# The first two of eight additions into K on GpSimd: the feature stage of a metaformer layer with a deformable convolution

## The chip, the cores and the metric

The kernel runs on one core of a Trainium2 chip. The metric is the device time of one execution in microseconds. Before the change three runs gave 4802.49, 4813.44 and 4825.44; the median is 4813.44.

## The reference, cut to what matters

The whole program is one layer on x of shape (8, 256, 64, 64) in float32: a channel norm, a deformable 3x3 convolution with a residual, then a routed mixture of eight experts with a residual. The change lies in the part that turns the predicted offsets and masks into weights:

```python
v = xh @ vp_w.T + vp_b                       # values
om = depthwise3x3(x) @ om_w.T + om_b         # per pixel and group: 18 offsets, 9 masks
# bilinear sample of v at 9 shifted points, times the mask, summed over the points
out = einsum('nglpc,nglp->nglc', acc, m)
```

Where all offsets stay within one pixel, each of the nine points touches a 3x3 patch around its place, with a weight that is a product of a weight in x (times the mask) and one in y. The nine patches lie in a 5x5 window. So for each pixel and each of the eight groups the kernel computes 25 weights, K, and a later stage applies them to the values.

## The kernel before, in words

The layer runs as stages one behind the other: features (conv_features), deform, route, experts, combine. Only the feature stage is touched. It takes an image (8 of them) in NCH = 8 chunks of N = 512 pixels, 64 chunks in all. A chunk is 4 tiles of 128 pixels with 8 groups, so TG = 32 pairs of tile and group stand along the free dimension of a 128-partition tile.

The stage is a software pipeline. Each engine walks the same list of steps, and in a step it works on several chunks at once: chunk s - lag for each part, with lags NORM = -1, VALUE = 0, DIAG = 7, CONV = 8, OFFSETS = 9, WEIGHTS = 10, SUMS = 11, SPLIT = 12, LOWEST = 13. The order within a step is written out by hand for each engine; between engines there are only semaphores. There is no planner.

What each engine does in a step:

- TensorE: variance sums (L380) and values (L386) of a new chunk, the mean (L393), offsets (L366, L370), the transposes of K into psK (L401), the transposes of the normed input (L412), and two of the nine taps of the depthwise convolution (L420).
- VectorE: the other seven taps for the two halves of the channels, 14 instructions `conv(u)` with u = 0 to 13 (L458). Between them stand other instructions: the reciprocal of the deviation (L505) after u = 3, four instructions that write the values VS (L467) after u = 5 to 8, and the additions into K (L482) after u = 9 to 13, five of the eight. Then come the subtraction of the mean from X (L514), the last three additions, KS = psK less its bfloat16 part (L521), and the weighing of x weights by the mask into MTX (L493).
- ScalarE: the x and y weights TENT from the offsets (L279 to L284), copies out of PSUM (L264, L290, L299), the square (L306), and the second bfloat16 part of K (L309), which it rounds from KS.
- GpSimd, in the order of its queue: the third bfloat16 part (L330), from KS and the second; then for the chunk in SUMS the product of MTX and y weights straight into K (L336) and the three products RM (L343, k = 0, 1, 2); then the clearing of K for the chunk behind it (L347), which waits for the transposes that read that buffer last.
- SyncE issues the loads and stores.

Eight additions sum the remaining eight taps' products from RM into K. Each adds a 3x3 patch to a window of K that is shifted by one row or column, so neighbours overlap, and each waits for the one before it by the semaphore k_add. Addition m = 0 also waits for k_first (L336) and for all three RM products (rm_done). TensorE's transposes wait for all eight (k_add at 8q + 8). K and TENT have two buffers, MTX and RM one. The order of VectorE's queue around the additions is:

```python
for u in range(DWN):
    conv(i, e, s, u)
    ...
    if u >= DWN - 5:
        add(i, e, s, u - (DWN - 5))
```

In the last steps of the stage (drain) there are no taps, and VectorE runs the weighing of the mask ahead of the additions.

Of the kernel before, what the change touches and what calls it, by code (L numbers as in the profile page):

```python
# [13 lines left out]
ALU = mybir.AluOpType  # L14
# [21 lines left out]
def conv_features(nc, x, dw_w, dw_b, om_w, om_b, vp_w, vp_b, ident_d, mean_d, turn_d,  # L36
# [16 lines left out]
    ZB = 2048  # L53
    LR = HW // C // NCH
    XM = W // (C // H)
    PE_TAPS = (0, 1)
    DVE_TAPS = tuple(t for t in range(9) if t not in PE_TAPS)
    DWN = KC * len(DVE_TAPS)
    with ExitStack() as ctx:
        def sb(name, shape, dt=F32):  # L60
            return ctx.enter_context(nc.sbuf_tensor(name, shape, dt))
# [4 lines left out]
        def sem(name):  # L66
            return ctx.enter_context(nc.semaphore(name))
# [8 lines left out]
        dwb_col = sb("dwb_col", [P, KC, P])  # L76
        dw_diag = sb("dw_diag", [P, len(PE_TAPS), KC, P])
        om_sb = sb("om_sb", [P, KC, OM])
# [19 lines left out]
        RM = sb("RM", [P, 3, TG, 3, PT])  # L98
        K = sb("K", [P, 2, TG, TAPP])
# [18 lines left out]
        tent_step, tent_done, mtx_done, rm_done = sem("tent_step"), sem("tent_done"), sem("mtx_done"), sem("rm_done")  # L118
        k_clr, k_first, k_add, tr_mm = sem("k_clr"), sem("k_first"), sem("k_add"), sem("tr_mm")
# [10 lines left out]
        def stage(i, e, s, lag):  # L130

            d, c = divmod(s - lag, NCH)
            if isinstance(i, int) and not 0 <= i + d < B:
                return []
            return [(i + d, c, (i + d) * NCH + c, (e + d) % 2)]
# [15 lines left out]
        def reach(eng, which, count):  # L151
            if not isinstance(count, int) or count > 0:
                eng.wait_ge(which, count)
# [4 lines left out]
        def stores(n, c, each):  # L158
            return n * (each * NCH // 2) + each * (c // 2)

        def value_rows(c):

            parts = []
            for r in range(2):
                rows = [HALO + RC * c + 2 * t + r for t in range(NT)]
                for by in range(NBY):
                    held = [t for t in range(NT) if 0 <= rows[t] - BH * by < RH]
                    if held:
                        parts.append((r, by, held[0], len(held), rows[held[0]] - BH * by))
            return parts  # L170

        def value_stores(n, c):

            before = [16 * len(value_rows(k)) for k in range(c % 2, NCH, 2)]
            return n * sum(before) + sum(before[:c // 2])

        @block.sync
        def _(sp):
# [36 lines left out]
        def _(act):  # L215
            act.wait_ge(zeroed, ZEROS)
            act.wait_ge(const_in, CONSTS)
            for t, tap in enumerate(PE_TAPS):
                for h in range(KC):
# [47 lines left out]
            def step(i, e, s):  # L267
# [24 lines left out]
                for n, c, q, par in stage(i, e, s, VALUE):  # L292
# [4 lines left out]
                    for t in range(NT):  # L297
                        dst = XL[:, par, t % KC, 1:1 + H, 1:1 + W].rearrange("p y (k m) -> p y k m", m=XM)
                        last = nc.scalar.activation(dst[:, :, :, LR * c + t // KC],  # L299
# [14 lines left out]
        @block.gpsimd  # L314
        def _(pool):
            nc.gpsimd.memset(omb_sb[:], 0.0).then_inc(zeroed, 1)
            nc.gpsimd.memset(dwb_col[:], 0.0).then_inc(zeroed, 1)
            nc.gpsimd.memset(ones[:], 1.0).then_inc(zeroed, 1)
            nc.gpsimd.memset(minus[:], -1.0).then_inc(zeroed, 1)
            nc.gpsimd.memset(eps[:], 1e-6).then_inc(zeroed, 1)  # L320
            nc.gpsimd.memset(room[:], 0.0).then_inc(zeroed, 1)
            nc.gpsimd.memset(zero[:], 0.0).then_inc(zeroed, 1)
            for k in range(2):
                nc.gpsimd.memset(XL[:, k, :, 0:H + 2:H + 1, :], 0.0).then_inc(zeroed, 1)
                nc.gpsimd.memset(XL[:, k, :, 1:H + 1, 0:W + 2:W + 1], 0.0).then_inc(zeroed, 1)

            def step(i, e, s):
                for n, c, q, par in stage(i, e, s, LOWEST):
                    pool.wait_ge(ks_mid, q + 1)
                    nc.gpsimd.tensor_tensor(KB[:, c % 2, 2], KS[:], KB[:, c % 2, 1], ALU.subtract).then_inc(ks_ready, 1)  # L330
                for n, c, q, par in stage(i, e, s, SUMS):
                    pool.wait_ge(mtx_done, q + 1)
                    ty = TENT[:, c % 2, :, :, 1::2].rearrange("p j t q -> p t j q")
                    pool.wait_ge(k_clr, q + 1)
                    kk = K[:, c % 2, :, 0:15].rearrange("p t (v u) -> p t u v", u=5)[:, :, 0:3]
                    nc.gpsimd.tensor_tensor(kk, MTX[:, :, 0].rearrange("p t (a b) -> p t a b", a=3),  # L336
                                            ty[:, :, 0].rearrange("p t (a b) -> p t a b", a=3), ALU.mult) \
                        .then_inc(k_first, 1)
                    reach(pool, k_add, 8 * q)
                    for k in range(3):  # L340
                        first = 1 if k == 0 else 0
                        mtx = MTX[:, :, k, :].unsqueeze(2).broadcast_to([P, TG, 3 - first, PT])
                        nc.gpsimd.tensor_tensor(RM[:, k, :, first:], mtx, ty[:, :, first:], ALU.mult).then_inc(rm_done, 1)  # L343
                for n, c, q, par in stage(i, e, s, WEIGHTS):
                    reach(pool, tr_mm, q - 1)
                    pool.sem_inc(passed, 1)
                    nc.gpsimd.memset(K[:, c % 2], 0.0).then_inc(k_clr, 1)  # L347

            stream(pool, step)

        @block.tensor
        def _(pe):
# [22 lines left out]
            def step(i, e, s):  # L375
# [39 lines left out]
                for n, c, q, par in stage(i, e, s, DIAG):  # L415
                    pe.wait_ge(xl_done, n * NCH + NCH)
                    for h in range(KC):
                        reach(pe, dw_step, q * DWN + h - 1)
                        for k, t in enumerate(PE_TAPS):
                            last = nc.tensor.matmul(  # L420
                                psF[:, h], dw_diag[:, k, h],
                                XL[:, par, h, RC * c + t // 3:RC * c + t // 3 + RC, t % 3:t % 3 + W],
                                start=(k == 0), stop=(k == len(PE_TAPS) - 1))
                        last.then_inc(diag_mm, 1)
# [4 lines left out]
        def _(dve):  # L429
# [41 lines left out]

            def add(i, e, s, m):
                for n, c, q, par in stage(i, e, s, SUMS):
                    j, k = divmod(m + 1, 3)
                    if m == 0:
                        dve.wait_ge(k_first, q + 1)
                        dve.wait_ge(rm_done, 3 * q + 3)
                    else:
                        dve.wait_ge(k_add, q * 8 + m)
                    at = 5 * k + j  # L480
                    kk = K[:, c % 2, :, at:at + 15].rearrange("p t (v u) -> p t v u", u=5)[:, :, :, 0:3]
                    nc.vector.tensor_tensor(kk, kk, RM[:, j, :, k].rearrange("p t (a b) -> p t b a", a=3),  # L482
                                            ALU.add).then_inc(k_add, 1)

            def weights(i, e, s):
                for n, c, q, par in stage(i, e, s, WEIGHTS):
# [8 lines left out]
            def step(i, e, s):  # L495
                drain = isinstance(i, int) and i > B
                if drain:
                    weights(i, e, s)
                for u in range(DWN):
                    conv(i, e, s, u)  # L500
                    if u == 3:
                        for n, c, q, par in stage(i, e, s, VALUE):
                            dve.wait_ge(std_done, q + 1)
                            reach(dve, xl_done, q - 1)
                            nc.vector.reciprocal(RSTD[:, c % 2], STD[:]).then_inc(rstd_done, 1)  # L505
                    if 5 <= u < 5 + NT:
                        value(i, e, s, u - 5)
                    if u >= DWN - 5:
                        add(i, e, s, u - (DWN - 5))
                for n, c, q, par in stage(i, e, s, NORM):  # L510
                    dve.wait_ge(x_in[c % 2], stores(n, c, 16) + 16)
                    dve.wait_ge(mean_done, q + 1)
                    xs = X[:, c % 2]
                    nc.vector.tensor_tensor(xs, xs, psM[:].unsqueeze(1).broadcast_to([P, KC, N]), ALU.subtract) \  # L514
                        .then_inc(sub_done, 1)
                for m in range(5, 8):
                    add(i, e, s, m)
                for n, c, q, par in stage(i, e, s, SPLIT):
                    dve.wait_ge(ks_high, q + 1)
                    reach(dve, ks_ready, q)  # L520
                    nc.vector.tensor_tensor(KS[:], psK[:], KB[:, c % 2, 0], ALU.subtract).then_inc(rest, 1)  # L521
                if not drain:
                    weights(i, e, s)

            stream(dve, step)


# [1338 lines left out]
```

## Time and profile before

| what | value |
|---|---|
| median of three runs | 4813.44 us |
| the profiled execution's own time | 4821.38 us |
| its span in the trace | 4819.8 us |
| feature stage | start to about 1360 us |
| VectorE busy over the span | 2769.4 us (57%) |
| GpSimd busy over the span | 1306.7 us (27%) |
| TensorE busy over the span | 3883.2 us (81%) |
| additions into K (L482), mean of one | 475 ns, 512 of them |

The shares over the span mix five stages with different limits, so the stage is to be read by itself. In a row of a timeline the first number is the start, the second the time from the start of the first to the end of the last instruction of the row, and a bracket at the end gives the idle time of that engine before it and what ended it.

### The profile page before, as it was taken

What the parts mean: (1) busy time and instruction counts of PE and PEld (TensorE: products, weight loads), DVE (VectorE), ACT (ScalarE), POOL (GpSimd) and SP (SyncE); (2) the same over time, 40 slices, a digit from 0 to 9 for tenths busy, and PEclk for the clock granted to TensorE, in tenths of its full rate; (3) what the DMA queues carried; (4) which work ended last, traced back from release to release, by engine and by line L of the source; (5) the groups of instructions that cost most, each with busy time, mean ns of one, the idle gap of its engine ahead of it and who ended that gap; (6) DMA issues with size and microseconds to landing.
All of it is one profiled execution on the core that took longest, in us unless ns stands there. A gap on an engine that the chain in (4) does not pass through costs nothing. (4 is left out here: it accounts for less than half of the span.)

```text
span 4819.8 us, 96678 instructions
## 1 busy us (share of the span) xinstructions
PE 3883.2 (81%) x33202; PEld 3242.4 (67%) x33202; DVE 2769.4 (57%) x5709; ACT 2157.8 (45%) x3576; POOL 1306.7 (27%) x1237
## 2 busy tenths in 40 slices
PE   7898899897538787787776599999999999996233
PEld 5666666665336555565666589999999999995222
DVE  1799999999724333334666755555555555553222
ACT  2355455554312222221222266666666666664222
POOL 0255455555521111111554400000000000002565
PEclk7999999999757777777555599999999999997555
DMA  4566666664268888885444353444444444444787
GB/s 126 148 182 178 185 189 186 180 184 149 72 168 231 222 227 222 240 224 150 140 139 135 122 174 136 143 156 137 137 154 145 136 146 153 136 141 138 242 251 243
DMA packets 546189, 815.38 MB, mean 169 GB/s; under 512 B 53969, under 2 KB 401758, under 8 KB 540350
## 3 DMA queue, kind: packets, MB, share of 16 engines
q1 hardware_dynamic: 446462, 518.24, 36.5%
q0 software_dynamic: 54000, 171.49, 10.6%
q10 hardware_dynamic: 45408, 121.58, 8.3%
q8 instruction: 177, 2.90, 0.3%
q14 instruction: 142, 1.16, 0.1%
HBM read 491.39 MB, written 319.75 MB: 168 GB/s over the span
## 5 line engine op out<-in xcount | busy, mean ns | idle before, releaser
L1567 DVE TENSOR_TENSOR h_split<-HM,h_split 128x512 fp32r<-128x512 f32 x568 | 386.8, 691 | 481.3 <-ACT h_split L1532 481.3
L1470 PE MATMUL psY<-w_split,h_split 128*128 128x256 f32 x2272 | 634.1, 279 | 0.0
L1550 ACT ACTIVATE HM<-psH,b_sb 128x512 f32<-128x512 f32 x568 | 390.6, 688 | 533.5 <-PE psH L1472 533.5
L1471 PE MATMUL psY<-w_split,h_split 128*128 128x256 f32 x2272 | 628.0, 276 | 0.0
L1472 PE MATMUL psY<-w_split,h_split 128*128 128x256 f32 x2272 | 627.8, 276 | 0.0
L458 DVE SCALAR_TENSOR_TENSOR psF<-XL,dw_sb,psF 128x512 f32<-128x512 f32 x768 | 546.6, 747 | 15.8 <-PE psF L420 14.6
L1457 POOL DMA_DIRECT2D ye<-Y x71 | 54.1, 762 | 1564.5 <-DVE Y L1594 1519.6
L1470 PE MATMUL psH<-x_split,w_split 128*128 128x512 f32 x1136 | 442.0, 389 | 8.6 <-DVE w_split L1567 8.6
L1472 PE MATMUL psH<-x_split,w_split 128*128 128x512 f32 x1136 | 448.2, 395 | 0.0
L1471 PE MATMUL psH<-x_split,w_split 128*128 128x512 f32 x1136 | 445.8, 392 | 0.0
L1471 PEld LDWEIGHTS psY<-w_split,h_split 128*128 128x128 f32 x2272 | 426.9, 188 | 0.0
L1470 PEld LDWEIGHTS psY<-w_split,h_split 128*128 128x128 f32 x2272 | 426.8, 188 | 0.0
L1472 PEld LDWEIGHTS psY<-w_split,h_split 128*128 128x128 f32 x2272 | 426.6, 188 | 0.0
L420 PE MATMUL psF<-XL,dw_diag 128*128 128x512 f32 x512 | 286.7, 712 | 145.5 <-DVE F L458 136.5
L343 POOL TENSOR_TENSOR RM<-MTX,TENT 128x864 f32<-128x864 f32 (+1 forms) x192 | 372.2, 1970 | 0.0
L809 PE MATMUL psD<-A,V 120*32 120x48 f32 (+1 forms) x11264 | 221.2, 241 | 170.5 <-issue 127.9
L1716 PE MATMUL p_psT<-p_ident,YG 128*128 128x128 f32 x512 | 126.0, 427 | 280.9 <-DVEq L1760 280.9
L685 DVE COPY A<-psA 120x384 f32<-120x384 f32 (+2 forms) x384 | 188.1, 510 | 276.8 <-PE psA L792 270.1
L1532 ACT ACTIVATE h_split<-HM 128x512 fp32r<-128x512 f32 x568 | 345.5, 621 | 0.0
L1567 DVE TENSOR_TENSOR w_split<-w_sb,w_split 128x2048 fp32r<-128x2048 f32 x142 | 319.1, 2289 | 44.5 <-ACT w_split L1538 44.5
L809 PEld LDWEIGHTS psD<-A,V 120*32 120x32 f32 x11264 | 185.2, 135 | 230.9 <-issue 213.8
L1204 POOL DMA_INDIRECT xe<-XT,IDX x256 | 246.6, 963 | 246.1 <-ACT XT L1185 109.5
(177 smaller groups left out, 7946.5 us busy)
## 6 DMA issues: line engine op xcount, KB each, us to landing
w_sb<-in_w SPq DMA_DIRECT2D x142, 1024.0 KB, 8.1
V<-v_blk SPq DMA_DIRECT2D x704, 120.0 KB, 5.2
taps_t<-KB SPq DMA_DIRECT2D x128, 384.0 KB, 3.4
xe<-zero ACTq DMA_DIRECT2D x40, 1024.0 KB
p_XR<-xe SPq DMA_DIRECT2D x71, 512.0 KB, 4.3
ye<-Y POOLq DMA_DIRECT2D x71, 512.0 KB, 4.4
X<-in_x SPq DMA_DIRECT2D x64, 512.0 KB, 5.3
XC<-x SPq DMA_DIRECT2D x64, 512.0 KB, 4.1
```

The costliest lines, as they stand in the source:

```text
L343: nc.gpsimd.tensor_tensor(RM[:, k, :, first:], mtx, ty[:, :, first:], ALU.mult).then_inc(rm_done, 1)
L420: last = nc.tensor.matmul(psF[:, h], dw_diag[:, k, h], XL[:, par, h, RC * c + t // 3:RC * c + t // 3 + RC, t % 3:t % 3 + W], start=(k == 0 ...
L458: nc.vector.scalar_tensor_tensor(out, src, dw_sb[:, h, t:t + 1], acc, ALU.mult, ALU.add) \
L685: nc.vector.tensor_copy(dst, src).then_inc(a_out[1], 1)
L809: last = nc.tensor.matmul(psD[CG * g:CG * (g + 1), r % 2, NPOS * bx:NPOS * bx + size], V[:, s % 2, k, P * h + CG * g:P * h + CG * (g + 1)] ...
L1204: pool.indirect_dma_start(out=xe, out_offset=bass.IndirectOffsetOnAxis(ap=IDX[:, c % 2, t:t + 1], axis=0), in_=XT[:, c % 2, t], in_offset= ...
L1470: nc.tensor.matmul(out, a[0], b[0], start=start, stop=False)
L1471: nc.tensor.matmul(out, a[0], b[1], start=False, stop=False)
L1472: return nc.tensor.matmul(out, a[1], b[0], start=False, stop=stop)
L1532: nc.scalar.activation(HS[:, 0, m], HM[:, m % HB], ACT.Copy).then_inc(h_high, 1)
L1550: nc.scalar.activation(HM[:, m % HB], psH[:, m % 2], ACT.Relu, bias=B1[:, s, m:m + 1]) \
L1567: return nc.vector.tensor_tensor(part, whole, high, ALU.subtract)
```

## The change

A helper sum_of(c, m) gives the window of K and the products that addition m adds. GpSimd gets the first POOL_ADDS = 2 additions, in its queue behind the RM products and ahead of the clearing of K. VectorE keeps additions 2 to 7: four behind u = 10 to 13, two behind the subtraction of the mean. The increments of the semaphore "passed" stand between a wait and the work after it; nothing waits for it in this stage.

```diff
+    POOL_ADDS = 2
...
+        def sum_of(c, m):
+
+            j, k = divmod(m + 1, 3)
+            at = 5 * k + j
+            return (K[:, c % 2, :, at:at + 15].rearrange("p t (v u) -> p t v u", u=5)[:, :, :, 0:3],
+                    RM[:, j, :, k].rearrange("p t (a b) -> p t b a", a=3))
...
                         nc.gpsimd.tensor_tensor(RM[:, k, :, first:], mtx, ty[:, :, first:], ALU.mult).then_inc(rm_done, 1)
+                    for m in range(POOL_ADDS):
+                        if m == 0:
+                            pool.wait_ge(k_first, q + 1)
+                            pool.wait_ge(rm_done, 3 * q + 3)
+                        else:
+                            pool.wait_ge(k_add, q * 8 + m)
+                        pool.sem_inc(passed, 1)
+                        kk, term = sum_of(c, m)
+                        nc.gpsimd.tensor_tensor(kk, kk, term, ALU.add).then_inc(k_add, 1)
...
             def add(i, e, s, m):
                 for n, c, q, par in stage(i, e, s, SUMS):
-                    j, k = divmod(m + 1, 3)
-                    if m == 0:
-                        dve.wait_ge(k_first, q + 1)
-                        dve.wait_ge(rm_done, 3 * q + 3)
-                    else:
-                        dve.wait_ge(k_add, q * 8 + m)
-                    at = 5 * k + j
-                    kk = K[:, c % 2, :, at:at + 15].rearrange("p t (v u) -> p t v u", u=5)[:, :, :, 0:3]
-                    nc.vector.tensor_tensor(kk, kk, RM[:, j, :, k].rearrange("p t (a b) -> p t b a", a=3),
-                                            ALU.add).then_inc(k_add, 1)
+                    dve.wait_ge(k_add, q * 8 + m)
+                    kk, term = sum_of(c, m)
+                    nc.vector.tensor_tensor(kk, kk, term, ALU.add).then_inc(k_add, 1)
...
-                    if u >= DWN - 5:
-                        add(i, e, s, u - (DWN - 5))
+                    if u >= DWN - 4:
+                        add(i, e, s, POOL_ADDS + u - (DWN - 4))
...
-                for m in range(5, 8):
+                for m in range(POOL_ADDS + 4, 8):
                     add(i, e, s, m)
```

## Rows read from the trace of the kernel before

**Rows 1.** Busy time by stretch: us, then each engine, clock granted, DMA share, GB/s

```profile
227.00:1150.00 923.00, 828.16 (x3905) 617.35 (x3905) 878.76 (x1552) 486.15 (x801) 481.89 (x300) 0.96 0.64 184
```

**Rows 2.** VectorE's waits, 227 to 1150 us: total us, times, longest

```profile
DVE K L482 <- POOL RM L343: 20.7, 31, 0.8
DVE VS L467 <- PE psVal L386: 17.2, 21, 4.0
```

**Rows 3.** Timeline of VectorE, one turn: start us, us

```profile
448.15 1.22 DVE L521 TENSOR_TENSOR KS<-psK,KB 128x1024 f32<-128x1024 f32 x1
...
459.30 0.48 DVE L482 TENSOR_TENSOR K<-K,RM 128x288 f32<-128x288 f32 x1 [0.68 <-POOL RM L343]
459.69 0.75 DVE L458 SCALAR_TENSOR_TENSOR psF<-XL,dw_sb,psF 128x512 f32<-128x512 f32 x1
460.35 0.47 DVE L482 TENSOR_TENSOR K<-K,RM 128x288 f32<-128x288 f32 x1
...
465.00 1.51 DVE L482 TENSOR_TENSOR K<-K,RM 128x288 f32<-128x288 f32 x3
466.42 1.22 DVE L521 TENSOR_TENSOR KS<-psK,KB 128x1024 f32<-128x1024 f32 x1
```

**Rows 4.** Timeline of ScalarE and GpSimd in the same turn

```profile
449.40 1.06 ACT L309 ACTIVATE KB<-KS 128x1024 bf16<-128x1024 f32 x1 [1.49 <-DVE KS L521]
450.53 2.14 POOL L330 TENSOR_TENSOR KB<-KS,KB 128x1024 bf16<-128x1024 f32 x1 [8.49 <-ACT KB L309]
452.63 0.86 POOL L336 TENSOR_TENSOR K<-MTX,TENT 128x288 f32<-128x288 f32 x1
453.44 5.83 POOL L343 TENSOR_TENSOR RM<-MTX,TENT 128x576 f32<-128x576 f32 x3
459.19 0.97 POOL L347 MEMSET K<- 128x1024 f32 x1
```

**Rows 5.** Timeline of VectorE and GpSimd, a turn without a wait at the addition

```profile
484.70 1.21 DVE L521 TENSOR_TENSOR KS<-psK,KB 128x1024 f32<-128x1024 f32 x1
...
489.96 5.83 POOL L343 TENSOR_TENSOR RM<-MTX,TENT 128x576 f32<-128x576 f32 x3
...
495.83 0.48 DVE L482 TENSOR_TENSOR K<-K,RM 128x288 f32<-128x288 f32 x1
...
502.96 1.22 DVE L521 TENSOR_TENSOR KS<-psK,KB 128x1024 f32<-128x1024 f32 x1
```

**Rows 6.** Timeline of VectorE in the last image, from the 52nd KS

```profile
1167.05 1.22 DVE L521 TENSOR_TENSOR KS<-psK,KB 128x1024 f32<-128x1024 f32 x1
...
1178.20 0.48 DVE L482 TENSOR_TENSOR K<-K,RM 128x288 f32<-128x288 f32 x1 [2.30 <-POOL RM L343]
```

**Rows 7.** Timeline of VectorE: the 1st and the 60th KS

```profile
227.25 1.22 DVE L521 TENSOR_TENSOR KS<-psK,KB 128x1024 f32<-128x1024 f32 x1
...
1305.13 1.22 DVE L521 TENSOR_TENSOR KS<-psK,KB 128x1024 f32<-128x1024 f32 x1
```

**Rows 8.** Timeline of GpSimd in the route stage

```profile
2743.02 0.96 POOL L1204 DMA_INDIRECT xe<-XT,IDX  x1 [0.30 <-issue]
```

**Rows 9.** Timeline of TensorE and GpSimd: transposes and clearing of K

```profile
1123.12 1.04 PE L401 MATMUL psK<-turn_sb,K 128*128 128x128 f32 x8
...
1124.32 0.95 POOL L347 MEMSET K<- 128x1024 f32 x1 [0.17 <-PE psK L401]
```

**Rows 10.** Timeline of VectorE: two long waits at VS

```profile
436.82 0.48 DVE L467 SCALAR_TENSOR_TENSOR VS<-psVal,RSTD,vpb_bc 128x256 f32<-128x256 f32 x1 [1.75 <-PE psVal L386]
...
589.24 0.48 DVE L467 SCALAR_TENSOR_TENSOR VS<-psVal,RSTD,vpb_bc 128x256 f32<-128x256 f32 x1 [4.04 <-PE psVal L386]
```

**Rows 11.** Timeline of GpSimd and VectorE, a draining turn

```profile
1310.41 5.75 POOL L343 TENSOR_TENSOR RM<-MTX,TENT 128x576 f32<-128x576 f32 x3
...
1317.31 4.05 DVE L482 TENSOR_TENSOR K<-K,RM 128x288 f32<-128x288 f32 x8
1321.27 1.22 DVE L521 TENSOR_TENSOR KS<-psK,KB 128x1024 f32<-128x1024 f32 x1
```

## The prediction

> **What bounds the kernel now.** I looked at three things in turn: what is busy in the feature stage, which waits VectorE meets there, and then, instruction by instruction, one turn of that stage.
>
> The table of stretches says that VectorE is busy for 878.76 of 923 us between 227 and 1150 us, 95%, and GpSimd for 481.89, 52% [rows 1]. Read alone, that makes VectorE the bound, with GpSimd as the engine to give work to. The list of VectorE's waits in the same stretch is the first warning: 31 times it sat before an addition into K until GpSimd's last product was there, 20.7 us in all, and 21 times before VS until TensorE's values were there, 17.2 us [rows 2].
>
> The timeline of one turn shows a closed ring. I count a turn from one KS (line 521) to the next. KS starts at 448.15. ScalarE rounds KS from 449.40 to 450.46, GpSimd subtracts from 450.53, makes the first product into K at 452.63 and the three RM products from 453.44 to 459.27. VectorE's first addition starts at 459.30, having idled 0.68 us for them; from there its own queue runs without a gap to the next KS at 466.42 [rows 3, 4]. Every link starts within 0.1 us of the end of the one before it, or overlaps it, and the turn takes 18.27 us: 11.15 to the first addition and 7.12 from there. GpSimd's 9 idle us in a turn are no reserve, since it spends them waiting for a rounding that hangs on VectorE's KS.
>
> Turns in which no wait for GpSimd is listed look different but are not. In one of them the last RM product ends at 489.96 + 5.83 = 495.79, the first addition starts at 495.83, and the turn from 484.70 to 502.96 is 18.26 us [rows 5]. VectorE idled at VS instead, and came to its addition just as RM was ready.
>
> The last image is a test that the kernel makes for us. There VectorE has no VS and no subtraction of the mean. Its wait before the first addition grows from 0.68 to 2.30 us, while the distance from KS to that addition stays at 1178.20 - 1167.05 = 11.15 us [rows 6]. Taking work from VectorE ahead of the addition bought only idle time. So the ring sets the time, and not VectorE's sum of work. From the 1st KS at 227.25 to the 52nd at 1167.05 there are 51 turns, and from there to the 60th at 1305.13 eight shorter ones, 138.08 / 8 = 17.26 us each [rows 6, 7].
>
> **What the change does to a turn.** Two of VectorE's eight additions leave its queue; six remain, the first of them one place later, behind the 11th convolution tap (u = 10). Two additions join the ring on GpSimd between the RM products and VectorE's first.
>
> Gone from the ring: the addition and the tap between the old first addition and the next one, 460.35 - 459.30 = 1.05 us, and one of the three additions behind the subtraction of the mean. Three take 1.51 us with 0.48 for one, so each further one costs (1.51 - 0.48)/2 = 0.51 [rows 3]. Together 1.56 us. The tap isn't saved: it now runs while VectorE waits anyway.
>
> Added to the ring: two additions of 128x288 on GpSimd. The nearest row is its own product of the same size with two inputs in SBUF, 0.86 us [rows 4]; VectorE takes 0.48 for such an addition. The least would be the distance to the next start, 0.81 us (452.63 to 453.44), but that is for an instruction that waits for nothing. I take 0.86. The Trainium skill, "GPSIMD Engine Reference", section 3 (Performance versus the Vector engine), gives 1.96 for the ratio of the two engines in an addition of 2048 elements; by it the addition would be an estimated 0.93 us and the change some 8 us dearer than my sum. The row is of this engine and this size, so I stay with it.
>
> Each of the two also waits for the completion of the instruction before it on its own engine, with an increment of the semaphore "passed" between wait and work. No row of before shows such a handover within GpSimd. From below: VectorE's additions in a row, each waiting for the one before, lose 0.51 - 0.48, 0.03 us; I use 0.04. From above: 0.30 us between GpSimd's indirect transfers, whose spacing the trace calls issue [rows 8]. The nearest is the clearing of K (line 347), with the same wait and increment: TensorE's transposes end at 1123.12 + 1.04 = 1124.16, it starts at 1124.32, 0.16 later [rows 9]. I take 0.15 for each.
>
> The ring gains 2 x (0.86 + 0.15) = 2.02 and loses 1.56: **0.46 us longer a turn**. With 0.04 and the spacing of 0.81 it is 0.14; with 0.30 it is 0.76.
>
> Behind the two additions in GpSimd's queue stands the clearing of K. It starts at 459.19 now [rows 4] and would move by 2 us to about 461.2; the work behind it is the next turn's, which GpSimd begins 18.27 us after 450.53, at 468.8, so at least 6 us cover it. GpSimd issues no DMA in this stage, and SP's queue keeps its order. VectorE's waits: the 0.68 us before the first addition goes, and about 2.05 us appear before line 482's new first one (0.68 - 0.66 for the tap, then 2.02).
>
> **Turns that differ.** Two of the 51 are longer because VectorE gets its VS late, by 1.75 us at 436.82 and by 4.04 at 589.24 [rows 10]. There RM was ready before VectorE came; it keeps what it sheds, 0.39 + 0.51 = 0.90 us a turn (0.39 = 1.05 less 0.66 for a tap). The same goes for the two chunks ahead of the 1st KS, where the ring isn't closed yet. That is -3.6 us. Then 49 + 8 = 57 turns remain: 57 x 0.46 = +26.2. Behind the 60th KS come three draining turns without taps. In the first two VectorE weighs the mask between RM and its additions: RM ends at 1310.41 + 5.75 = 1316.16, the eight additions start at 1317.31 and KS at 1321.27, 5.11 after RM [rows 11]. After the change it is 2.05 to the first addition and 3.96 - 2 x 0.51 = 2.94 from there, 4.99: -0.12 each. In the last there is no mask to weigh: 3.96 from a start 0.1 us after RM (the trace of the other turns has such gaps) becomes 2.05 + 2.94, +0.9. The sum is 26.2 - 3.6 + 0.7 = **+23.3 us**. The later stages see the same data and stay.
>
> The profiled execution takes 4821.4 us (span 4819.8), 8 us over the median of 4813.4, so I set the change against its own time, 4844.7, and give for a median 4813.4 + 23.3 = 4837. A measurement of this kernel can tell about 0.5% from no change, 24 us, and my sum is just at that line. With the low price of the handovers it is 57 x 0.14 - 3.6 + 0.6 = +5, with the high one 57 x 0.76 - 3.6 + 1.3 = +41: 4818 to 4854.
>
> **Rivals.** (1) *VectorE is the bound after all, and the change is faster.* The Trainium skill, "Perfetto Trace Analysis", section Identifying the Most-Contended Engine, says to take the engine of highest occupancy first, and that is VectorE at 95%. As a mechanism here: if the ring had slack, each of 64 chunks would give back 0.90 us, -58 us, 4756. For it: the 95%, and the turns without a listed wait for RM. Against it: rows 5 and 6, where the turn is 18.26 us in such a turn as well, and where less work for VectorE made only more idle. It decides from the point at which GpSimd's second addition ends no later than VectorE comes to its slot; it would need 2 us of slack and there are 0. If only the 19 turns with a short wait at VS had it (21 listed, less the two of rows 10), the sum would be 38 x 0.46 - 19 x 0.90 - 3.6 + 0.7 = -3. I give it 0.07, 0.04 of it beyond 0.5%.
>
> (2) *The additions cost more on GpSimd than the product does* (in place, K in steps of 5, beside VectorE's taps on SBUF), say 1.1 us: 57 x 2 x 0.24 = +27 more, +51, 4864. Against it: the product into K writes in such steps too, and the RM products run beside taps at an even 1.9 us each. 0.08.
>
> (3) *TensorE becomes late.* A longer turn gives it longer gaps, and its taps and values may run at the lower clock; the late VS of 4.04 us shows what that can look like. VectorE's 2.05 us before the addition absorb the first 2; if 3.5 us stood at VS in each of the 49 turns, 1.4 more would reach the ring, +69 on the +23, 4906. Against it: the granted clock is 0.96 in the stretch, and the 19 short waits at VS, (17.2 - 4.04 - 1.75) / 19 = 0.6 us each, were absorbed. 0.05.
>
> **Chances.** The forecast (ring longer by 0.14 to 0.76 us a turn) has 0.80. Within it the 24 us line is crossed from a handover of 0.16 us on, so 0.36 above and 0.44 below. Slower: 0.36 + 0.08 + 0.05 = 0.49. Same: 0.44 + 0.03 = 0.47. Faster: 0.04. The range runs from just under the low end to case (2), 4815 to 4864, and leaves out (1), (3) and the tails.
>
> **What will show it.** Right: KS to KS at 18.7 us in the middle and 17.7 in the last image; on GpSimd a new group of 128 additions of about 0.86 us with gaps near 0.15; the wait before VectorE's first addition released by that group, 2 us (3.7 in the last image); VectorE's busy share down to some 89%. Wrong: turns under 18.27 us would refute the ring; turns at 18.7 with a wait at VS that is longer than 2 us would say case (3); new additions of 1 us or more, case (2); gaps of 0.05 or 0.3 would be my handover mis-sized.

## The result, and the profile after

The changed kernel is slower: 4857.35 us (median of 5 runs, 4854.22 to 4863.98) against 4809.09 us (also 5 runs) for the kernel before; ratio 1.0101, 95% interval 1.0078 to 1.0124. The prediction was 4837 within 4815 to 4864, with 0.49 for slower by over 0.5%. Its profiled execution takes 4861.38 us with a span of 4859.8, so the spans differ by 40.0 us. Of that the feature stage holds all: its last KS starts at 1400.64 us instead of 1357.06, 43.6 later.

The stretch from 227 to 1150 us, with the columns of [rows 1]: VectorE went from 878.76 to 807.96 us busy, GpSimd from 481.89 to 559.72.

```profile
227.00:1150.00 923.00, 812.34 (x3775) 601.32 (x3774) 807.96 (x1402) 474.85 (x774) 559.72 (x385) 0.95 0.61 178
```

VectorE's waits in the changed kernel, 227 to 1180 us (total us, times, longest). They answer to [rows 2]: 20.7 us for GpSimd's products became 81.6 us for its additions.

```profile
DVE K L493 <- POOL K L360: 81.6, 44, 2.4
DVE VS L484 <- PE psVal L403: 33.0, 25, 2.8
```

The timeline of one turn of the changed kernel, VectorE, ScalarE and GpSimd together, which answers to [rows 3, 4]. Line numbers have moved: KS is L531, VectorE's addition L493, GpSimd's L360.

```profile
457.19 1.22 DVE L531 TENSOR_TENSOR KS<-psK,KB 128x1024 f32<-128x1024 f32 x1
458.44 1.06 ACT L317 ACTIVATE KB<-KS 128x1024 bf16<-128x1024 f32 x1 [0.98 <-DVE KS L531]
459.58 2.13 POOL L338 TENSOR_TENSOR KB<-KS,KB 128x1024 bf16<-128x1024 f32 x1 [7.11 <-ACT KB L317]
461.67 0.86 POOL L344 TENSOR_TENSOR K<-MTX,TENT 128x288 f32<-128x288 f32 x1
462.48 5.82 POOL L351 TENSOR_TENSOR RM<-MTX,TENT 128x576 f32<-128x576 f32 x3
468.48 1.00 POOL L360 TENSOR_TENSOR K<-K,RM 128x288 f32<-128x288 f32 x1 [0.18 <-POOL RM L351]
469.66 1.00 POOL L360 TENSOR_TENSOR K<-K,RM 128x288 f32<-128x288 f32 x1 [0.18 <-POOL K L360]
470.69 0.48 DVE L493 TENSOR_TENSOR K<-K,RM 128x288 f32<-128x288 f32 x1 [2.37 <-POOL K L360]
...
475.34 1.00 DVE L493 TENSOR_TENSOR K<-K,RM 128x288 f32<-128x288 f32 x2
476.25 1.22 DVE L531 TENSOR_TENSOR KS<-psK,KB 128x1024 f32<-128x1024 f32 x1
```

The ring is the same, with two links more. The products end 462.48 + 5.82 = 468.30, 11.11 us after KS; before it was 11.12. Then come 0.18 + 1.00 + 0.18 + 1.00 + 0.03 = 2.39 us to VectorE's addition, and 476.25 - 470.69 = 5.56 to KS. The turn is 19.06 us instead of 18.27. VectorE idles 2.37 of them.

### The profile page after: what moved, and what is told of

It is laid out like the page before. It is cut to its first block and busy times, and to the rows that moved or that the text cites. A ratio compares the mean times of both kernels' runs of the same rounds, so it can differ in the third digit from the quotient of the medians.

```text
span 4859.8 us, 96772 instructions
## 1 busy us (share of the span) xinstructions
PE 3900.9 (80%) x33202; PEld 3253.0 (67%) x33202; DVE 2717.4 (56%) x5581; ACT 2163.9 (45%) x3576; POOL 1435.6 (30%) x1365
## 5 line engine op out<-in xcount | busy, mean ns | idle before, releaser
L437 PE MATMUL psF<-XL,dw_diag 128*128 128x512 f32 x512 | 300.7, 742 | 177.5 <-DVE F L475 168.5
L437 PEld LDWEIGHTS psF<-XL,dw_diag 128*128 128x128 f32 x512 | 116.1, 239 | 323.2 <-issue 208.8
```

The lines of the kernel that those rows point to most:

```text
L437: last = nc.tensor.matmul(psF[:, h], dw_diag[:, k, h], XL[:, par, h, RC * c + t // 3:RC * c + t // 3 + RC, t % 3:t % 3 + W], start=(k == 0 ...
```

## The experiments

Twelve kernels, in four groups. "Turn" is the median distance from KS to KS over the first 50 turns; the last image has its own median. The kernel before ran again beside each group, and the ratio is of medians to those runs. Where the table says "one run", the kernel ran once, for its timeline, and has no ratio.

| kernel | turn, us | last image, us | ratio to before (95%) |
|---|---|---|---|
| before | 18.29 | 17.26 | 1 |
| changed | 19.07 | 17.95 | 1.0101 (1.0078 to 1.0124) |
| e1_no_inc | 18.88 | 17.82 | one run |
| e2_layout | 19.92 | 18.87 | one run |
| e3_one | 18.40 | 17.29 | 1.000 (0.9989 to 1.001) |
| e4_later | 17.77 | 16.73 | 0.9925 (0.9911 to 0.994) |
| e5_order | 24.19 | 16.85 | 1.0531 (1.0503 to 1.0558) |
| e6_order_adds | 24.33 | 17.61 | 1.0576 (1.0554 to 1.0597) |
| e7_mult | 19.07 | 17.97 | one run |
| e8_no_k | 18.42 | 17.33 | one run |
| e9_order2 | 18.05 | 16.98 | 0.9963 (0.9951 to 0.9975) |
| e10_order2_adds | 18.84 | 17.74 | 1.007 (1.0052 to 1.0087) |
| e11_scratch | 19.05 | 17.95 | one run |
| e12_one_late | 17.37 | 16.21 | 0.9897 (0.9881 to 0.9914) |

### Is it the ring? One addition, and the place alone

e3_one, on the changed kernel:

```diff
-    POOL_ADDS = 2
+    POOL_ADDS = 1
```

> POOL_ADDS = 1: one addition on GpSimd, seven on VectorE, of which four stand behind u = 10 to 13 and three behind the subtraction of the mean. Ring theory, with the measured 0.18 + 1.01 for one addition on GpSimd: 11.12 us to the end of RM, 1.19 + 0.03, then 6.07 from VectorE's first addition to KS: a turn of 18.41 us, +0.14 on before's 18.27, so some 8 us in 57 turns: about 0.2% slower than before. Rival (the two engines' loads decide, the more VectorE sheds the better or the worse in proportion): half of the changed kernel's +0.80 a turn, 18.67 us, +23 us.

Measured: 18.40 us a turn, ratio 1.000. The rival's 18.67 is excluded. In the whole kernel the forecast was 0.2% slower, and that lies above the interval; the last KS starts 3.3 us later than before, where 8 were expected. One addition costs 0.11 us a turn and two cost 0.78, which a rule in proportion to the load cannot give: the first brings 1.21 us into the ring and takes out a tap and an addition (1.05), the second brings 1.18 and takes out only one of the additions behind the subtraction of the mean, 0.51.

e4_later, on the kernel before, all eight additions on VectorE:

```diff
-                    if u >= DWN - 5:
-                        add(i, e, s, u - (DWN - 5))
+                    if u >= DWN - 4:
+                        add(i, e, s, u - (DWN - 4))
...
-                for m in range(5, 8):
+                for m in range(4, 8):
```

> The kernel before with all eight additions on VectorE, and only the place of the first one moved as the change moves it: four behind u = 10 to 13 and four behind the subtraction of the mean. Ring theory: from the end of RM the ring has one tap and one interleaved addition less and one more in the tail, 7.12 - 1.05 + 0.51 = 6.58 us, and VectorE's wait for RM goes to nearly nothing: a turn of about 17.73 us, 0.54 less than before, -31 us or 0.6% faster than before, although VectorE does the same work. Rival (VectorE's load is the bound and the place is nothing): 18.27 to 18.4 us a turn, no change, since one more addition waits for its neighbour.

Measured: 17.77 us a turn, 4788.63 us, ratio 0.9925. This is half of the change (the place) without the other half (the engine), and it is faster than before. So the change consists of a gain of 0.52 us a turn by the place and a loss of 1.30 by the two additions on GpSimd. VectorE executes as many instructions as before; in the middle turns it only comes to the first addition when RM is there, with no wait for RM listed.

### What makes GpSimd's addition dearer than its product?

e1_no_inc, on the changed kernel:

```diff
-                        pool.sem_inc(passed, 1)
                         kk, term = sum_of(c, m)
```

> The changed kernel without the increment of the semaphore passed between the wait and each of GpSimd's two additions. In the changed kernel each addition starts 0.18 us behind the end of the instruction that it waits for and takes 1.01 us. Theory A (the handover within GpSimd has a part for the increment): the gap falls to about 0.08 us, as from ScalarE to GpSimd (450.46 to 450.53), and the turn from 19.07 to about 18.87 us. Theory B (the increment is free, the gap is all of completion and wake-up): gap 0.18, turn 19.07. Either way the addition stays at 1.01 us; if it falls to 0.86, the increment was also what made it longer.

Measured: theory A. The turn is 18.88, 0.19 less. The two additions now stand as one row, in which 2.07 us hold two of 1.00 and a gap of about 0.08, and the first starts 0.09 after RM:

```profile
646.43 5.83 POOL L351 TENSOR_TENSOR RM<-MTX,TENT 128x576 f32<-128x576 f32 x3
...
652.35 2.07 POOL L359 TENSOR_TENSOR K<-K,RM 128x288 f32<-128x288 f32 x2
```

So half of the handover of 0.18 is the increment between wait and work. The addition stays at 1.00.

e2_layout changes the order in which the patch is walked, on both engines:

```diff
-            return (K[:, c % 2, :, at:at + 15].rearrange("p t (v u) -> p t v u", u=5)[:, :, :, 0:3],
-                    RM[:, j, :, k].rearrange("p t (a b) -> p t b a", a=3))
+            return (K[:, c % 2, :, at:at + 15].rearrange("p t (v u) -> p t u v", u=5)[:, :, 0:3],
+                    RM[:, j, :, k].rearrange("p t (a b) -> p t a b", a=3))
```

> The changed kernel with the 3x3 patch of every addition, on both engines, walked in the other order: the product from RM is read contiguously and K in steps of 5, as GpSimd's product into K (0.86 us) writes it. Theory C (the walk over the product in steps of 3 makes GpSimd's addition 1.01 instead of 0.86 us): 0.86 us, turn 18.77 us. Theory D (the walk does not matter; it is the addition in place, or an instruction that finds GpSimd's pipeline empty): 1.01 us and 19.07 us. VectorE's additions stay at 0.48 us by both.

Measured: for GpSimd theory D, 1.00 us as before. The expectation that VectorE would not care was wrong. Groups of VectorE by shape in this kernel, 227 to 1150 us (busy us, mean ns):

```profile
L493 DVE TENSOR_TENSOR K<-K,RM 128x288 f32<-128x288 f32 x279 | 191.8, 688 | 71.9 <-POOL K L360 70.3
```

It takes 688 ns instead of 475, the stretch from VectorE's first addition to KS grows from 5.57 to 6.41 us, and the turn is 19.92. Of the two orders the kernel's is the faster one.

e7_mult, e8_no_k and e11_scratch change GpSimd's instruction. Each leaves out or alters a part of K, as its expectation says, so its results are not those of the reference and only the feature stage is read.

```diff
-                        nc.gpsimd.tensor_tensor(kk, kk, term, ALU.add).then_inc(k_add, 1)
+                        nc.gpsimd.tensor_tensor(kk, kk, term, ALU.mult).then_inc(k_add, 1)      # e7_mult
+                        nc.gpsimd.tensor_tensor(kk, term, term, ALU.add).then_inc(k_add, 1)     # e8_no_k
+                        nc.gpsimd.tensor_tensor(scr[:], kk, term, ALU.add).then_inc(k_add, 1)   # e11_scratch
```

> The changed kernel with GpSimd's two additions made multiplications, in place and on the same operands; K is then not the sum that the reference has, and what follows works on other data, so only the feature stage is read. Theory E (it is the operation: an addition takes GpSimd 1.01 us where a product takes 0.86): 0.86 us each. Theory F (it is the operands: K read and written in place through the window with steps of 5): 1.0 us.

> The changed kernel with GpSimd's two additions reading the product from RM twice and not K; K then lacks what it held in those windows, and only the feature stage is read. Theory F (K as an input through the window, or in place, is dear): 0.86 us each. Theory E (the operation) or G (any instruction that waits for the one before it on GpSimd): 1.0 us. With the multiplication at 1.0 as well, G is what is left.

> The changed kernel with GpSimd's two additions reading K and the product as they do, and writing to a contiguous tile of their own, so that K lacks these two products; only the feature stage is read. The multiplication took 1.00 us as the addition does, and without K as an input it was 0.68. Theory F1 (K as an input through its window of threes in steps of 5 is dear): still about 1.0 us. Theory F2 (writing K in place is dear): 0.86 us or less.

GpSimd's group in each, 227 to 1150 us, in this order: e7_mult

```profile
L360 POOL TENSOR_TENSOR K<-K,RM 128x288 f32<-128x288 f32 x96 | 95.9, 999 | 17.6 <-POOL K L360 8.9 <-POOL RM L351 5.7 <-issue 3.1
```

then e8_no_k

```profile
L360 POOL TENSOR_TENSOR K<-RM 128x288 f32<-128x288 f32 x100 | 67.7, 677 | 18.3 <-POOL K L360 9.2 <-POOL RM L351 5.7 <-issue 3.4
```

and e11_scratch

```profile
L361 POOL TENSOR_TENSOR scr<-K,RM 128x288 f32<-128x288 f32 x96 | 95.2, 991 | 17.7 <-POOL scr L361 8.9 <-POOL RM L352 5.7 <-issue 3.1
```

A multiplication costs 999 ns, an addition that doesn't write K 991, one that doesn't read K 677. So it is neither the operation, nor writing K in place, nor that it waits for the instruction before it (e8 waits as well). It is which two operands it reads: K's window and the product walked in steps of 3 together 1.00, the product twice 0.68, and MTX with TENT in the kernel's own product 0.86. Why the pair matters was not taken apart further; in e2 it was 1.00 in the other walk too. VectorE's taps beside it are not the cause either: in the last draining turns of the changed kernel, where VectorE stands idle, GpSimd's additions still take 0.97 and 0.98 us. The turns fit the ring in all three: with 0.68 it gives 19.07 - 2 x 0.32 = 18.43 for e8, measured 18.42.

### Can the ring be opened? Orders of GpSimd's queue

e5_order and e6_order_adds move line 330 (the third bfloat16 part) behind the clearing of K, on the kernel before and on the changed one:

```diff
-                for n, c, q, par in stage(i, e, s, LOWEST):
-                    pool.wait_ge(ks_mid, q + 1)
-                    nc.gpsimd.tensor_tensor(KB[:, c % 2, 2], KS[:], KB[:, c % 2, 1], ALU.subtract).then_inc(ks_ready, 1)
                 for n, c, q, par in stage(i, e, s, SUMS):
...
                     nc.gpsimd.memset(K[:, c % 2], 0.0).then_inc(k_clr, 1)
+                for n, c, q, par in stage(i, e, s, LOWEST):
+                    ...
```

> The kernel before with one block of GpSimd's queue moved: the third bfloat16 part of K (line 330, which waits for VectorE's KS by way of ScalarE) goes behind the three RM products and the clearing of K instead of ahead of them. Nothing is taken off any engine. Ring theory: the products then hang on VectorE's MTX alone, RM ends about 9.0 us after KS starts (MTX ends at 2.25, then 0.81 + 5.83) and not 11.1, ahead of VectorE's arrival at its first addition at 10.5; the ring is open, the wait for RM is gone, and VectorE's queue sets the turn: about 17.6 us instead of 18.27, up to 17.8 where VS is late, and 15 to 16 in the last image. In all 35 to 50 us less than before, ratio 0.990 to 0.993. Rival (VectorE's load alone was the bound all along, the wait only noise beside late values of TensorE): 18.2 us, no change.

> The changed kernel (two additions on GpSimd) with the same move of the third bfloat16 part behind the clearing of K. Ring theory: the same two additions that cost 0.80 us a turn now run in GpSimd's idle time: RM ends 9.0 us after KS, the additions at 11.4, VectorE comes to its first slot at 11.1, then 5.56 us to KS: about 16.95 us a turn against 18.27 before and 19.07 in the changed kernel, if TensorE keeps up: its work in a turn is 16 us at the full clock and 17.6 in turns with taps at the lower one, so 17.0 to 17.4. In all 60 to 85 us under before, ratio 0.983 to 0.988. Rival (additions on GpSimd are slow and lengthen the stage wherever they stand): slower than the kernel that has the move alone.

Both missed badly: turns of 24 us, ratios 1.0531 and 1.0576. TensorE's waits in e5_order, 227 to 1150 us:

```profile
PE psM L393 <- DMA X<-in_x: 207.8, 37, 9.1
```

I had looked at GpSimd's queue and not at SyncE's. The load of the next X stands in SyncE's step behind the store that waits for the third part. The clearing of K waits for TensorE's transposes, and these stand behind the mean of the next X in TensorE's queue. So the load waited for the store, the store for the part, the part for the clearing, the clearing for the transposes and these, by TensorE's order, for the load of the turn before: a new ring, longer than the old. Rows of one turn of e5_order show it, from one mean of X (L393) to the next, 24.95 us later:

```profile
639.07 3.78 PE L393 MATMUL psM<-X,mean_w 128*128 128x512 f32 x4 [6.87 <-DMA X<-in_x]
...
644.55 1.04 PE L401 MATMUL psK<-turn_sb,K 128*128 128x128 f32 x8
645.74 0.95 POOL L344 MEMSET K<- 128x1024 f32 x1 [12.50 <-PE psK L401]
646.65 2.14 POOL L347 TENSOR_TENSOR KB<-KS,KB 128x1024 bf16<-128x1024 f32 x1
648.96 1.35 SPq L193 DMA_DIRECT2D taps_t<-KB  x2
...
658.43 0.76 SPq L205 DMA_DIRECT2D X<-in_x  x1
...
664.02 3.47 PE L393 MATMUL psM<-X,mean_w 128*128 128x512 f32 x4 [7.22 <-DMA X<-in_x]
```

In the last image no X is loaded, and there the turn is 16.85 us in e5_order.

e9_order2 and e10_order2_adds put the part between the RM products (and additions) and the clearing, and SyncE's store behind its load:

```diff
                 for n, c, q, par in stage(i, e, s, SUMS):
...
+                for n, c, q, par in stage(i, e, s, LOWEST):
+                    ...
                 for n, c, q, par in stage(i, e, s, WEIGHTS):
                     reach(pool, tr_mm, q - 1)
```

> The move of e5_order missed: there the third bfloat16 part stood behind the clearing of K, which waits for TensorE's transposes, and SyncE's load of the next X stood behind the store that waits for that part; TensorE then waited 208 us for X, ahead of those transposes. This kernel is the one before with the part directly behind the RM products and ahead of the clearing, and with that store last in SyncE's step, behind the load of X. Ring theory: both rings are open, VectorE's queue sets the turn, 17.6 to 17.8 us against 18.27, and some 15 to 16 in the last image: 30 to 50 us less than before, ratio 0.990 to 0.994. Rival (TensorE and the loads hang on more than this store, so that a shorter turn isn't to be had): TensorE still waits for X, and the turn stays over 18.2 us.

> The changed kernel with the same two moves as e9_order2. Ring theory: the two additions, 0.80 us a turn dearer in the closed ring, run in GpSimd's idle time now and VectorE sheds 0.90 us: 16.95 us a turn, up to 17.4 if values come late from TensorE; 60 to 80 us under before, ratio 0.983 to 0.988, and under e9_order2. Rival (TensorE, with about 16 to 17.6 us of work in a turn, or the load of X, is next in line): the turn is as in e9_order2, 17.6, and the additions bring nothing.

TensorE's wait for X is gone in both; which of the two moves was needed for that was not told apart. e9 comes to 18.05 us a turn and 0.9963, short of the 17.6 to 17.8; e10 to 18.84 and 1.007, nowhere near 16.95. The timeline of e10_order2_adds shows what took the gain:

```profile
653.99 1.01 POOL L357 TENSOR_TENSOR K<-K,RM 128x288 f32<-128x288 f32 x1 [0.18 <-POOL RM L348]
...
655.17 0.99 POOL L357 TENSOR_TENSOR K<-K,RM 128x288 f32<-128x288 f32 x1 [0.18 <-POOL K L357]
656.12 2.14 POOL L360 TENSOR_TENSOR KB<-KS,KB 128x1024 bf16<-128x1024 f32 x1
656.20 2.40 DVE L493 TENSOR_TENSOR K<-K,RM 128x288 f32<-128x288 f32 x1 [0.22 <-POOL K L357]
...
674.96 2.13 POOL L360 TENSOR_TENSOR KB<-KS,KB 128x1024 bf16<-128x1024 f32 x1
675.98 1.44 DVE L493 TENSOR_TENSOR K<-K,RM 128x288 f32<-128x288 f32 x1
```

VectorE's addition takes 2.40 us instead of 0.48: it starts 0.08 after GpSimd's subtraction and ends 0.34 after it does (658.26 and 658.60). GpSimd's own duration, 2.14, is what it always is. Nothing in the program connects the two instructions. Of the additions that start between 227 and 1150 us, 45 in e10 and 32 in e9 took over 0.8 us, and all of these ran beside that subtraction; in the kernels before and after there is none.

How long the addition lasts is not the point, but when it ends. In the next turn of e10 VectorE waits 1.17 us for VS, comes later to its addition and is held for 1.44 us only, and again the addition ends 0.33 us after the subtraction. In both kinds of turn that end is about 13.75 us after KS and the next KS 5.09 after it, 18.84 in all. So the ring is closed again by another way: KS, MTX, GpSimd's products, its additions and its subtraction, and then VectorE's addition, though no semaphore connects the last two. In e9 it is the same without GpSimd's additions: the subtraction ends 11.06 us after KS, the addition, held for 1.02 us, at 11.40, and KS comes 6.64 later, 18.04. With an addition of 0.47 it would have been an estimated 10.38 + 0.47 + 6.64 = 17.49. In the last image, where 15 to 16 us were forecast, e9 has additions of 2.3 us and a turn of 16.98.

VectorE's taps, which read one operand from PSUM, run beside GpSimd's tensor instructions at their usual 0.75, and its additions beside the clearing of K (50 of them in the kernel before) at 0.48.

The Trainium skill, "SBUF — State Buffer", section SBUF: two separate sides, says that a VectorE operation with two SBUF inputs and a GpSimd operation that reads SBUF take an exclusive lock on a shared pair of ports, and that "the other fully blocks". The traces agree, 2.40 us against 0.48, and on the clearing as well, which reads nothing.

### A version that beats both

e12_one_late takes what was learned: GpSimd's queue stays in its order, one addition goes to GpSimd without the increment, and VectorE's seven stand later, two behind u = 12 and 13 and five behind the subtraction of the mean.

```diff
+    POOL_ADDS = 1
...
-                        pool.sem_inc(passed, 1)
...
+                    if u >= DWN - 2:
+                        add(i, e, s, POOL_ADDS + u - (DWN - 2))
...
+                for m in range(POOL_ADDS + 2, 8):
                     add(i, e, s, m)
```

> The changed kernel with one addition on GpSimd, without the increment of passed ahead of it, and VectorE's seven placed two behind u = 12 and 13 and five behind the subtraction of the mean. GpSimd's queue keeps its order. Ring theory: 11.12 us to the end of RM, 0.09 + 1.00 + 0.03 for GpSimd's addition, then 0.66 + 0.39 twice less than from the first slot: 5.0 us to KS, 17.24 in all; VectorE's queue is 17.59 less three interleaved additions of 0.39 plus two in a row of 0.51, 17.44, and is the longer one: a turn of about 17.45 to 17.7 us (the upper end if TensorE's values come late), against 18.27 before and 17.77 with eight additions on VectorE and the first one place later. In all 35 to 48 us under before, ratio 0.990 to 0.993. Rival (nothing under 17.77 is to be had, since TensorE is next in line): the turn stays at 17.75 to 17.9 and the ratio at 0.9925 or above, with longer waits at VS.

Measured: 4762.5 us against 4809.74, ratio 0.9897 (0.9881 to 0.9914), a turn of 17.37 us, even 0.07 under the reckoned 17.44. As reckoned, VectorE's own queue is now the longer of the two: the ring alone would take 12.22 + 0.03 + 5.01 = 17.26, and VectorE comes to its first addition 0.15 us after GpSimd's is done. The wait for VS fell to 1.3 us in all. In this turn VectorE waits for nothing before its additions:

```profile
642.52 0.99 POOL L359 TENSOR_TENSOR K<-K,RM 128x288 f32<-128x288 f32 x1
643.67 0.48 DVE L492 TENSOR_TENSOR K<-K,RM 128x288 f32<-128x288 f32 x1
644.72 0.47 DVE L492 TENSOR_TENSOR K<-K,RM 128x288 f32<-128x288 f32 x1
646.24 2.52 DVE L492 TENSOR_TENSOR K<-K,RM 128x288 f32<-128x288 f32 x5
648.67 1.22 DVE L530 TENSOR_TENSOR KS<-psK,KB 128x1024 f32<-128x1024 f32 x1
```

e12_one_late differs from the changed kernel in three things at once, and they were not run one by one. Nor was a kernel with these places and all eight additions on VectorE; by the same sum its queue would take 17.44 + 0.51 = 17.95 us, an estimate, more than e4's 17.77.

## Why the prediction held, and where it missed

**The ring** held. It gave the sign against VectorE's 95% of busy time, and with measured links it forecast the turns of e3 and e4 to within 0.05 us and fits e8 afterwards; for e12 it was rightly said that VectorE's queue would outlast the ring. It did not give e5, e6, e9 and e10, where another ring, over X or over VectorE's addition beside GpSimd's subtraction, took its place. The wait that replaces the old one was forecast at 2.05 us and is 2.37; the place, after u = 10, is the one named.

**The size** was about half of what came: +23.3 us forecast, +40.0 in the spans, +48.3 in the medians. The measured 4857.35 lies 3 us above the high end of the forecast's own sum, 4854; it is within 4815 to 4864 only because the range ran on to the price of rival (2). So the sign was earned and the place in the range was not. The step that failed is "I take 0.86" for GpSimd's addition. It was taken from the product of the same size, and the addition takes 1.00 because of the operands that it reads. Two of them in 57 turns are 57 x 2 x 0.14 = 16 us. Rival (2) had this mechanism with 1.1 us and got 0.08 as its chance, on the argument that the product into K walks in such steps as well; it writes in them, and reads others. The sign named for that rival, additions of 1 us or more, is what the trace shows, but two of its three reasons don't hold: writing in place costs at most 0.01 us (e11), VectorE's taps at most 0.03 (the draining turns). The third, the steps over K, stays open: without K as an input it was 0.68 (e8), with K walked in the other order still 1.00 (e2).

**The handover** was put at 0.15 us and is 0.18: 57 x 2 x 0.03 = 3.4 us. The clearing of K, whose wait and increment were the model, was the right row; e1 shows that the increment is half of it. Together the ring grew by 0.78 us in the middle turns and 0.69 in the last image, 49 x 0.78 + 8 x 0.69 = 43.7, where 26.2 stood. With the turns and stages below the balance is +17.5 from the ring, +2.7 from the draining turns, +2.5 from the start, -2.8 from the two long turns and -3.5 from the later stages: 16.4 of the 16.7 us between +23.3 and +40.0.

**Turns that differ**: the two long ones were 19.69 and 24.51 us and are 19.08 and 20.57, 4.6 us less together where 1.8 was forecast. The longer one, from the 20th KS to the 21st, can't be credited to the change: it is 20.57 in the changed kernel, 24.09 in e7, which differs only in the operation of two instructions, and an ordinary 18.86 in e1. What sets it was not tried. The start of the ring gained nothing: the 1st KS came at 227.96 instead of 227.25, where -1.8 was forecast; over all kernels it lies anywhere between 225.8 and 229.8, so this term can't be read from one run.

**The draining turns** were wrong in kind: -0.12 us each was forecast for the first two, and they became about 1.1 longer, 17.21 and 17.22 against 16.14 and 16.11 (the third, forecast at +0.9, went from 15.05 to 16.26). The timeline of the changed kernel:

```profile
1350.61 5.74 POOL L351 TENSOR_TENSOR RM<-MTX,TENT 128x576 f32<-128x576 f32 x3
...
1356.52 1.90 POOL L360 TENSOR_TENSOR K<-K,RM 128x288 f32<-128x288 f32 x1 [0.17 <-issue]
1356.54 1.05 DVE L503 TENSOR_TENSOR MTX<-OMS,TENT 128x864 f32<-128x864 f32 x1
1358.60 0.97 POOL L360 TENSOR_TENSOR K<-K,RM 128x288 f32<-128x288 f32 x1 [0.18 <-POOL K L360]
1359.61 3.03 DVE L493 TENSOR_TENSOR K<-K,RM 128x288 f32<-128x288 f32 x6 [2.02 <-POOL K L360]
```

Here GpSimd's addition stands beside VectorE's weighing of the mask, which has two inputs in SBUF, and takes 1.90 us: it is the one that waits, though its row starts 0.02 us earlier. The forecast of 2.05 us from RM to VectorE's first addition let the weighing run at no cost while GpSimd adds, and they don't run together.

**Rivals (1) and (3)** did not come. VectorE's waits for TensorE at VS grew from 17.2 to 33.0 us and were absorbed by the wait behind them, as the reckoning with 2.05 us of cover said.

**The later stages** took 3462.7 us from the last KS to the end of the span before and 3459.2 after, 3.5 less without a change in them. Over the other kernels with the reference's results the same stages took 3447.0 to 3471.6 us, so 3.5 is within their spread.

## What to carry to other kernels

Before giving an instruction to an idle engine, look for the ring: follow one turn from an instruction back to itself, and if every link starts as the last ends, only what stands in the ring counts, whichever engine has the load, until the ring is shorter than the busiest queue. Then the place of a dependent instruction in a queue can be worth more than the engine: one place later gave 0.75% here, the two additions on GpSimd then took 1.8% (1.0101 against 0.9925), and one addition there with the right places took 1.03% off the time of the kernel before. And before moving a wait in one queue, read the queues of all engines that depend on it, the one that only issues DMAs too, and look which instructions will then run side by side.

## What the runs showed that I had not expected

- VectorE's tensor instruction with two inputs in SBUF and GpSimd's with such inputs hold each other up, in both directions: 2.40 us for VectorE's 0.48 beside GpSimd's 2.14, and 1.90 for GpSimd's 1.00 beside VectorE's 1.05. Taps with one operand in PSUM don't take part.
- GpSimd's cost for 288 elements depends on what it reads: 0.68 (one tile read twice), 0.86 or 1.00 us. Addition and multiplication cost the same.
- An increment of a semaphore between a wait and the work behind it costs 0.09 us each time on GpSimd, when the wait is the thing that is late (e1: 0.18 to 0.09).
- VectorE's addition of 3x3 patches rose from 475 to 688 ns when the innermost step over K went from 1 to 5 elements (and that over the product from 3 to 1).
